# Loads in order of need, a bias product moved behind batch 0's keys, and layer-norm statistics taken batch by batch

### Which function is being tuned?

```python
def _layernorm(x, axis=-1, eps=1e-05):
    m = jnp.mean(x, axis=axis, keepdims=True)
    v = jnp.var(x, axis=axis, keepdims=True)
    return (x - m) / jnp.sqrt(v + eps)
...
        q = rms_norm(x @ Wq + bq, gq).reshape(b, -1, n, d)
        k = rms_norm(ctx_txt @ Wk + bk, gk).reshape(b, -1, n, d)
        v = (ctx_txt @ Wv + bv).reshape(b, -1, n, d)
        k_img = rms_norm(ctx_img @ Wk_img + bk_img, gk_img).reshape(b, -1, n, d)
        v_img = (ctx_img @ Wv_img + bv_img).reshape(b, -1, n, d)
        img_x = _attend(q, k_img, v_img)
        k_mask = jnp.arange(k.shape[1])[None, :] < context_lens[:, None]
        txt_x = _attend(q, k, v, k_mask)
        out = (txt_x + img_x).reshape(b, -1, n * d)
        return out @ Wo + bo
...
    x = x + _L0_xattn_ref(_layernorm(x, axis=-1), ctx_2048, ...)
    x = x + _L0_ffn_ref(_layernorm(x, axis=-1), ...)
```

### What does the change do?

The loads are split into five helpers and issued in another order; the attention loads the key half of the biases alone. On VectorE the queries of batch 0 are biased ahead of the sum of the value biases; `extras` waits for key_pos itself. TensorE's `bias_out` runs behind the last keys of batch 0, and GpSimd adds `bo2` for batch 0 behind `rest(0)`. The first layer norm's statistics are taken for batch 0, batch 1, batches 2 and 3, and batches 4 to 7, the last two groups in slots 3 and 35. The second layer norm's statistics are taken for each batch but the last in the slot behind its output, the first half's scale in the middle of the attention; the feed-forward part is left with two tiles and the second half's scale.

```diff
+STATS = (AT["xn"] + 2 * PERIOD - 5, AT["xn"] + 4 * PERIOD - 5)
...
                 load_keys(0)
-                g["load_rest"](sp)
+                g["load_biases"](sp, D)
+                g["load_masks"](sp)
                 sp.dma_start(kpos[:], g["key_pos"]).then_inc(pos_in, 16)
                 sp.dma_start(bvT[:], g["bvT"]).then_inc(pos_in, 16)
+                g["load_x"](sp, 1)
+                g["load_gains"](sp)
+                g["load_out"](sp)
                 load_keys(1)
+                g["load_x"](sp, 2)
...
-                    pool.wait_ge(stat_done, 1 if b == 0 else 2)
+                    pool.wait_ge(stat_done, (1, 2, 3, 3, 4, 4, 4, 4)[b])
...
                     for b, k in due(slot + 1, "kv"):
-                        if k == 0:
+                        if k == 0 and b:
                             add_bias(b)
                     for b, _ in due(slot - 1, "prime"):
                         rest(b)
+                        if b == 0:
+                            add_bias(b)
...
                         project_queries(b)
-                        if b == 0:
-                            bias_out()
                     for b, k in due(slot, "kv"):
                         project_keys(b, k)
+                        if b == 0 and k == NT - 1:
+                            bias_out()
...
                 def extras():
                     dve.wait_ge(g["m_in"], 48)
                     dve.wait_ge(zeroed, 4)
+                    dve.wait_ge(pos_in, 32)
...
                 stats(0, 1)
-                bias_rows()
                 for slot in range(FIRST, LAST):
+                    if slot == STATS[0]:
+                        stats(2, 4)
+                    if slot == STATS[1]:
+                        stats(4, B)
...
                         bias_queries(b)
                         if b == 0:
-                            bias_ready()
                             extras()
+                            bias_rows()
+                            stats(1, 2)
                     for b, k in due(slot, "kv"):
                         bias_keys(b, k)
-                        if b == 0 and k == NT - 1:
-                            stats(1, B)
...
                         rms_last(b)
+                        if b == 0:
+                            bias_ready()
...
                         output(b)
+                    for b, _ in due(slot - 1, "wo"):
+                        if b < B - 1:
+                            dve.wait_ge(ot_free, 6 * b + 6)
+                            second_stats(dve, c, g, range(b * QT, (b + 1) * QT))
+                    for b, _ in due(slot - 2, "wo"):
+                        if b == B // 2 - 1:
+                            second_scale(dve, c, g, 0)
+
+
+def second_stats(dve, c, g, tiles):
+
+    for t in tiles:
+        c.did(dve.bn_stats(g["bn2"][:, t, :], g["x1"][:, t, :]))
+    c.need(c.n)
+    for t in tiles:
+        c.did(dve.bn_aggr(g["mv2"][:, t, :], g["bn2"][:, t, :]))
+
+
+def second_scale(dve, c, g, h):
+
+    ts = slice(h * LOCAL, (h + 1) * LOCAL)
+    vr, rs, tv = [g[n][:, ts] for n in ("vr2", "rs2", "tv2")]
+    c.need(c.n)
+    c.link(dve.tensor_scalar(vr, g["mv2"][:, ts, 1], EPS_LN, None, ALU.add))
+    rsqrt(dve, c, rs, vr, tv)
+    return dve.scalar_tensor_tensor(g["nm2"][:, ts], g["mv2"][:, ts, 0], -1.0, rs, ALU.mult, ALU.mult)
...
                 def norm(h):
-                    pool.wait_ge(stat_done, h + 1)
+                    if h:
+                        pool.wait_ge(stat_done, 1)
...
-                stats(0)
                 norm(0)
-                stats(1)
+                second_stats(dve, c, g, range(NTOK - QT, NTOK))
                 dve.wait_ge(c_in, 48)
...
                 shifted(0)
+                scale()
                 norm(1)
...
-            def load_rest(q):
-                load_kinds(q, bkv, a["bkv"], kv_in)
+            def load_biases(q, cols):
+                load_kinds(q, bkv[:, :, 0:cols], a["bkv"][:, 0:cols], kv_in)
...
+            def load_x(q, part):
+                tiles = slice(QT, 2 * QT) if part == 1 else slice(2 * QT, NTOK)
+                q.dma_start(x1[:, tiles, :], x_rows[:, tiles, :]).then_inc(x_in[part], 16)
```

More of the change, by code:

```diff
@@ L1140, in stats @@
                 def stats(b0, b1):
-                    dve.wait_ge(g["x_in"][min(b0, 1)], 16)
+                    dve.wait_ge(g["x_in"][min(b0, 2)], 16)
                     cols = slice(b0 * QT, b1 * QT)
@@ L1346, in ffn @@
         m8, s8 = two("m8", [P, LOCAL * EXPERTS, 1]), two("s8", [P, LOCAL * EXPERTS, 1])
-        bn, mv = sb("bn2", [P, NTOK, 6]), sb("mv2", [P, NTOK, 2])
-        vr, rs, nm, tv = sb("vr2", [P, NTOK]), sb("rs2", [P, NTOK]), sb("nm2", [P, NTOK]), sb("tv2", [P, NTOK])
+        mv, rs, nm = g["mv2"], g["rs2"], g["nm2"]
         gw, inv = sb("gw", [P, 2, E_ALL]), sb("inv", [P, E_ALL], I32)
@@ L1801, in _, with scale @@
                 c = Chain(dve, dvc)
-                def stats(h):
-                    for t in range(h * LOCAL, (h + 1) * LOCAL):
-                        c.did(dve.bn_stats(bn[:, t, :], x1[:, t, :]))
+                def scale():
+                    second_scale(dve, c, g, 1).then_inc(stat_done, 1)
                 def norm(h):
[L1808 to L1816, removed]
+                    if h:
+                        dve.wait_ge(stat_done, 1)
                     for u in range(LOCAL // 2):
@@ L2022, in _ @@
         def _(sp):
-            g["load_rest"](sp)
+            g["load_biases"](sp, 2 * D)
+            g["load_masks"](sp)
+            g["load_gains"](sp)
+            g["load_out"](sp)
+            g["load_x"](sp, 1)
+            g["load_x"](sp, 2)
             for s, n in ((g["q_in"], 48), (g["kv_in"], 80), (g["g_in"], 80), (g["m_in"], 48), (g["o_in"], 48)):
@@ L2044, in everything, with _ @@
     attention(nc, g, NT_ALL, "all")
+    clear(nc, [cast])
+    with nc.Block() as block:
+        @block.vector
+        def _(dve):
+            c = Chain(dve, cast)
+            second_stats(dve, c, g, range(NTOK - QT))
+            second_scale(dve, c, g, 0)
 def build(nc, a, out):
@@ L2064, in build @@
         x1 = sb("x1", [P, NTOK, D])
+        g.update(bn2=sb("bn2", [P, NTOK, 6]), mv2=sb("mv2", [P, NTOK, 2]))
+        g.update({n: sb(n, [P, NTOK]) for n in ("vr2", "rs2", "nm2", "tv2")})
         idf, idb, row = sb("idf", [P, P]), sb("idb", [P, P], BF16), sb("row", [P, 1])
         ln_in, cast = sem("ln_in"), sem("c_cast")
-        x_in = [sem("x_in0"), sem("x_in1")]
+        x_in = [sem("x_in0"), sem("x_in1"), sem("x_in2")]
         q_in, kv_in, g_in, m_in, o_in = sem("q_in"), sem("kv_in"), sem("g_in"), sem("m_in"), sem("o_in")
@@ L2084, in load_kinds, with load_masks, load_gains, load_out @@
                 q.dma_start(dst[0:1, 1, :], src[0:1]).then_inc(done, 16)
-            def load_rest(q):
-                load_kinds(q, bkv, a["bkv"], kv_in)
+            def load_biases(q, cols):
+                load_kinds(q, bkv[:, :, 0:cols], a["bkv"][:, 0:cols], kv_in)
+            def load_masks(q):
+                q.dma_start(vmask[:], a["vmask"]).then_inc(m_in, 16)
+                q.dma_start(is_img[:], a["is_img"]).then_inc(m_in, 16)
+                q.dma_start(is_txt[:], a["is_txt"]).then_inc(m_in, 16)
+            def load_gains(q):
+                q.dma_start(gq[:], a["gq"].partition_broadcast(P)).then_inc(g_in, 16)
+                load_kinds(q, gk, a["gk"], g_in)
+            def load_out(q):
                 q.dma_start(wo[:], a["woT"]).then_inc(o_in, 16)
@@ L2120, in build @@
             g.update(wq=wq, wkv=wkv, wo=wo, bq=bq, gq=gq, bo=bo, bkv=bkv, gk=gk, vmask=vmask, is_img=is_img,
-                     is_txt=is_txt, len=ln, load_rest=load_rest)
+                     is_txt=is_txt, len=ln, load_biases=load_biases, load_masks=load_masks, load_gains=load_gains,
+                     load_out=load_out, load_x=load_x)
             few = nc.values_load(isfew[0:1, 0:1], min_val=0, max_val=1)
```

### Where does the old version spend its time?

One profiled execution on the slowest core, in us unless ns is written; L12 is line 12 of the kernel. 1 busy time (PEld: TensorE's weight loads), 2 busy tenths in 40 slices (PEclk: granted clock), 3 DMA queues, 4 the chain that ended last, 5 costly groups with the idle time before them and its releaser, 6 DMA issues.

```text
span 1036.2 us, 13171 instructions
## 1 busy us (share of the span) xinstructions
PE 898.9 (87%) x5229; PEld 581.5 (56%) x5260; DVE 565.5 (55%) x1257; ACT 317.4 (31%) x546; POOL 128.0 (12%) x113
## 2 busy tenths in 40 slices
PE   1447989897989897877398999999999999999996
PEld 1224655555555554553277756666666666666664
DVE  1267676868685868661796225353535343535333
ACT  0114656565656565653144010000000000000000
POOL 1031111202030202000551000010101010101000
PEclk9968999999999999996699999999999999999999
DMA  4300000000000000000401501212112030403001
GB/s 155 102 25 26 2 26 1 27 1 26 2 27 1 2 1 1 2 1 1 129 1 34 128 12 34 62 38 46 54 32 68 8 92 1 99 1 66 1 21 61
DMA packets 20059, 36.62 MB, mean 35 GB/s; under 512 B 3560, under 2 KB 14056, under 8 KB 18968
## 3 DMA queue, kind: packets, MB, share of 16 engines
q1 hardware_dynamic: 19848, 34.67, 12.8%
q10 hardware_dynamic: 144, 1.05, 0.3%
HBM read 32.30 MB, written 3.41 MB: 34 GB/s over the span
## 4 chain that ended last, share of the span: by engine, by line
PE 39%; DVE 10%; issue 2%; ACT 0%; DVEq 0%
PE psum L1617 11%; PE psum L1659 10%; PE psum L1608 3%; PE psum L1640 3%; PE psum L1642 3%; PE psum L1648 2%; DVE mu_w L1908 2%; PE psum L1590 2%; PE psum L1633 1%; PE psum L1575 1%; PE psum L1600 1%; DVE xhi L1828 1%; DVE x L1945 1%; DVE hh L1934 1%; PE psum L1609 1%
## 5 line engine op out<-in xcount | busy, mean ns | idle before, releaser
L1077 ACT ACTIVATE s_PT<-psum 128x1024 f32<-128x1024 f32 x128 | 131.5, 1027 | 98.5 <-PE psum L923 97.0
L1795 ACT ACTIVATE sg<-psum 128x512 f32<-128x512 f32 x32 | 19.1, 597 | 396.0 <-PE psum L1642 396.0
L1659 PE MATMUL psum<-DW,hh 128*128 128x256 f32 x512 | 121.4, 380 | 5.1 <-DVE hh L1934 3.1
L1238 DVE TENSOR_REDUCE s_mx<-psum 128x2 f32<-128x514 f32 x128 | 88.2, 689 | 52.6 <-PE psum L937 52.3
L1945 DVE SCALAR_TENSOR_TENSOR x<-psum,sums,x 128x256 f32<-128x256 f32 x128 | 56.0, 479 | 109.1 <-PE psum L1659 109.1
L1659 PEld LDWEIGHTS psum<-DW,hh 128*128 128x128 f32 x512 | 97.3, 191 | 31.8 <-issue 14.4
L937 PE MATMUL psum<-s_KT,s_QX 49*128 49x512 f32 x256 | 65.9, 512 | 39.7 <-DVE s_mx L1239 39.7
L1239 DVE TENSOR_REDUCE s_mx<-psum 128x2 f32<-128x510 f32 x128 | 86.8, 679 | 0.0
L1013 PE MATMUL psum<-s_PT,s_Vx 128*17 128x256 f32 x1280 | 85.7, 419 | 1.1 <-ACT s_PT L1077 1.1
L1920 DVE TENSOR_TENSOR aw<-psum,WB 128x512 f32<-128x512 f32 x32 | 22.1, 692 | 114.8 <-PE psum L1609 114.5
L992 PE MATMUL psum<-wkv,s_ctxT 128*128 128x512 f32 x160 | 77.8, 620 | 0.3 <-ACT s_Vx L1104 0.3
(11 more groups left out here) (193 smaller groups left out, 1440.2 us busy)
## 6 DMA issues: line engine op xcount, KB each, us to landing
WB<-w_dram SPq DMA_DIRECT2D x14, 512.0 KB
s_ctxT<-in_ctxT SPq DMA_DIRECT2D x8, 640.0 KB, 4.0
W<-in_w1T SPq DMA_DIRECT2D x8, 512.0 KB, 3.6
DW<-in_downT SPq DMA_DIRECT2D x8, 256.0 KB, 9.5
out<-x SPq DMA_DIRECT2D x4, 512.0 KB, 2.9
x<-in_x SPq DMA_DIRECT2D x1, 1792.0 KB, 10.7
wkv<-in_wkvT ACTq DMA_DIRECT2D x1, 1024.0 KB
MU<-in_muP SPq DMA_DIRECT2D x8, 128.0 KB, 4.2
```

Of the source, the lines that this page charges most:

```text
L1077: act.activation(PT[:, u % 8, :, :, :].rearrange("p a k n -> p (a k n)"), pair(1), ACT.Exp).then_inc(s_free, 1)
L1238: dve.tensor_reduce(mx[:, qt, 2 * hp:2 * hp + 2, 0:1], s_[:, :, 0:IMG], AX, ALU.max)
L1659: ins = pe.matmul(bank(OUT_Y)[:, (i % 2) * D:(i % 2 + 1) * D], hh[:, n % 2, k, i * P:(i + 1) * P], DW[n // NCH % 2][:, k, :], start=(k == ...
```

### What were the times without the change?

| | |
|---|---|
| time, median of 3 (lowest to highest) | 1036.26 us (1034.49 to 1040.11) |
| time of the profiled execution | 1037.94 us |
| its span in the trace | 1036.2 us |
| TensorE busy | 898.9 us (87%) |
| VectorE busy | 565.5 us (55%) |
| ScalarE busy | 317.4 us (31%) |
| GpSimd busy | 128.0 us (12%) |
| TensorE busy from 20 to 38 us | 0.00 us |
| TensorE and VectorE busy from 150 to 200 us | 45.46 and 36.34 us |
| TensorE and VectorE busy from 500 to 520 us | 8.96 and 19.06 us |

### What happened to the run time?

The edit saved 0.53% of the run time.

The changed kernel took 1029.62 us, the median of 20 runs (1025.97 to 1035.93), against 1035.35 us before in as many; the ratio is 0.9947 with a 95% interval of 0.9928 to 0.9967. In these runs it is faster, by 5.7 us, about a third of what was forecast.

The account below looks back on a forecast made before the run. It took loads and VectorE's order to bound the start, VectorE work and waits for the maxima the attention, statistics and scale the feed-forward start: 1036.3 - 20 + 9 - 7 = 1018 us, range 1008 to 1027.

Parts of the forecast that it names:

- The start: Kernel start: queries biased at about 20 us, first key bias 12 to 15 us earlier, about 7 more from statistics; gain 20 us.
- The first key bias, put at 29 to 32 us: Kernel start: constants 3.4 us, one batch's statistics an estimated 4, small loads a few microseconds of waiting; 12 to 15 us earlier.
- of the 18 I charge 9: Inside attention: about 18 us of added VectorE work, slots of nearly 3 us with about 1 us of slack; loss 9 us.
- The feed-forward start: Feed-forward start: 6.2 us of statistics and scale go, some 2 of the second half, less 1 for weight waits; gain 7 us.
- The rival: Whole kernel: late small loads, VectorE's work all delaying TensorE and a wait for weights give about 1044 us; chance of slower 0.04.
- The middle one: The rival's attention part: VectorE's added 18 us all delay TensorE.
- The other two: The rival's remaining parts: small loads land near 32 us, so the start gives 10 us; the feed-forward start waits for its weights.

### Why was the prediction wrong?

**The main cause.** The forecast was 1018 us (1008 to 1027), the measured time 1029.62. The two late groups of first layer-norm statistics stand as blocks of 4.3 and 5.9 us on VectorE, each inside a single slot (one turn of the attention loop, some 3 us), and cost some 13.5 of the 22.2 us that the start gained. With the same instructions cut into pieces of about 1 us, one to a slot, the kernel took 1018.79 us, and TensorE's wait at the first of them went from 5.00 us to 1.28; with the work left out altogether it took 1016.45. So the block is most of the cost (10.8 us by the medians), and the 10.2 us of work cost 2.3 net when spread: 4.4 us of added waiting in the traces, less what a higher clock in that execution gave back. Whether the pieces bring that clock about no run shows.

**The start: right in mechanism and size.** It was said that VectorE waited for bvT, the load of the value biases, ahead of the queries and that the statistics of seven batches held up batch 0, worth 20 us. The first key transpose came 22.2 us earlier. The first key bias, put at 29 to 32 us, came at 26.89: no wait for the small loads was left.

**The step that failed: "of the 18 I charge 9".** The prediction added some 18 us of VectorE work inside the attention and took half of it as hidden, by a slack of 1 us in each slot. The amount was nearly right: the two blocks, seven second statistics of 1.03 us and a scale of 2.6 make 20.0 us. What it costs was not. From the first key transpose to the last output the kernel with the loads and the bias product alone took 418.70 us, and the changed kernel 439.04: the work cost 20.3 us, not 9. Of this the second norm's 9.8 us of work make 7.6 (426.28 with them alone added), and the two blocks' 10.2 us make 12.8. Half would have been near for small pieces, where the same 10.2 us added 4.4 us of waiting. Two things were missed. The slack is per slot and can't be saved up, so a block of 4.3 or 5.9 us has one slot's slack to hide in; nothing else ran on TensorE in the 5.00 and 4.09 us until the maxima were read. And each of these two stalls was paid twice: behind it TensorE ran at the lower of its two clocks, 1.2 of 2.4 GHz (granted clock 0.50 over 5 us, and 1.00 from the same matmuls on with the blocks left out), four key matmuls in 3.62 and 3.42 us instead of 1.88. Wait and slow matmuls together come to 6.70 and 6.61 us for the two blocks, where the stretches were 6.94 and 6.60 longer than with the blocks left out.

The Trainium skill, page "TensorE: Matmul & The Clock Gate", section "What's actually happening", says that the lower rate is TensorE's default and activity releases it. The trace agrees in that the clock is low behind the stalls, at 0.50, and full at the same matmuls without them, at 1.00.

**The sum by the traces.** The forecast was a gain of 20 us at the start, a loss of 9 in the attention and a gain of 7 in the feed-forward part. Against the kernel before, the changed one gains 22.2, loses 16.4 (422.63 to 439.04) and gains 6.2, together 12.0. The loss is 16.4 here and 20.3 above because with the loads alone the attention was itself 3.9 us shorter than before (418.70), most of it in faster matmuls (from the second to the last output TensorE was busy for 238.6 us, before for 242.0); why its clock was higher there stays open. By the medians the gain is 5.7, so 6.3 us more are missing than the traces account for.

**The feed-forward start: right, 7 us forecast.** At the start itself TensorE's first transposes come 5.3 us sooner behind the last output (7.84 us in place of 13.15), and the stretch from there to the end is 6.2 us shorter in the trace. Adding only the second norm's move to the loads and the bias product made it 8.2 shorter (546.77 to 538.57); but that stretch also changes without a change of program, 4.1 us between the kernel before and the loads alone, so these sizes are not sharp. The move has its price in the attention, 6.8 us after the second output (282.13 against 275.29), and by the medians it is worth nothing: 1020.31 us with the loads and the bias product alone, 1020.30 with this move added.

**The rival was half right.** The slower way named small loads that land late, VectorE's work wholly on TensorE's path, and a wait for weights at the feed-forward start, together 1044 us. The middle one came true in its sum, 20.3 us for 20.0 of work, though by another way than microsecond for microsecond: in blocks the work cost more than its length, in small pieces less. The other two did not come true.

**What stays open.** By the traces the change wins 12.0 us, by the medians 5.7, and in a repeat of 8 runs 1.1 with an interval across zero. The changed kernel's runs go from 1025.7 to 1037.3 us, and the longer ones have a lower mean clock; those with the two blocks cut, put back to the start or left out stayed between 1014.3 and 1023.0. The kernel before, which has no such blocks, went from 1032.9 to 1041.3, so it is not shown that the stalls cause the spread.

### What carries over to other kernels?

Work that is moved from a start onto a busy engine should be cut to the slack of one slot: here the same work cost 2.3 us in pieces and 13.2 in two blocks. Where the clock falls behind a stall of TensorE, count the stall as the wait plus the slower matmuls behind it, here 2.5 us on top of 4.1 to 4.2. And time the parts of a change singly: with the order of the loads and the bias product alone the kernel took 1020.31 us, less than with the whole change.

### What did the runs show of the hardware?

A short operation on VectorE costs nearly the same for 2, 4, 8 or 14 columns: one instruction of the reciprocal root's Newton steps took 0.16 us on 2 or 4 columns and 0.17 on 8 or 14, and one followed the other every 0.20 or 0.21 us. So cutting seven batches' statistics into three groups repeats a chain of 13 short operations, and 8.4 us of work became 13.7 (3.5, 4.3 and 5.9). The Trainium skill, page "VectorE: DVE Perf Modes", section "The TRN2 errata — SBUF-src ops pay a fixed extra latency per instruction", says that operations of VectorE that read from SBUF run slower than their specification by a fixed cost per instruction and not by a constant factor. Durations that hardly grow with the columns agree with a fixed cost; how much of it is the extra one no run here shows.

TensorE's clock fell to its lower level behind the waits of 5.00 and 4.09 us at the two blocks (granted 0.50 over the next 5 us, with TensorE busy throughout), and also behind a wait of 1.91 us that the kernels with and without blocks have in common (0.52 and 0.53 over 13.4 us).
